# A decoder layer on one core: cross-attention values in three packed row blocks instead of one block per batch element

**Trace summary.** How to read it: one execution, slowest core, us unless ns; L and a number is a source line. 1 busy time by engine, 2 the same in 40 slices (tenths; PEclk the granted TensorE clock), 3 DMA queues, 4 the chain that set the end, 5 groups by cost and what they waited for, 6 DMA issues and landing times. The chain is left out here.

```text
span 1481.8 us, 38330 instructions
## 1 busy us (share of the span) xinstructions
PE 1446.6 (98%) x14177; PEld 1219.8 (82%) x14177; DVE 1042.0 (70%) x2450; ACT 1056.3 (71%) x2130; POOL 442.1 (30%) x331
## 2 busy tenths in 40 slices
PE   8999999999999999999979999999999999999996
PEld 6788888888888888888858888888888888888885
DVE  5777676767666767677757777777777777777763
ACT  6776766676667676667647777787777877777773
POOL 2222222222222222222224443323334343343411
PEclk9999999999999999999989999999999999999998
DMA  7200000000000000000000000000000000000000
GB/s 230 70 2 0 0 0 0 0 0 0 0 0 0 0 0 0 0 0 0 2 1 1 2 7 7 7 7 7 7 0 7 7 7 7 7 7 0 7 8 15
DMA packets 21020, 15.66 MB, mean 11 GB/s; under 512 B 1339, under 2 KB 18683, under 8 KB 20987
## 3 DMA queue, kind: packets, MB, share of 16 engines
q1 hardware_dynamic: 20827, 15.18, 3.6%
q10 hardware_dynamic: 160, 0.03, 0.0%
HBM read 11.01 MB, written 4.19 MB: 10 GB/s over the span
## 5 line engine op out<-in xcount | busy, mean ns | idle before, releaser
L674 POOL TENSOR_TENSOR a_fq<-a_e_q,a_r_q 128x512 f32<-128x512 f32 x128 | 164.5, 1285 | 540.1 <-ACT a_e_q L556 540.1
L912 POOL TENSOR_TENSOR b_e<-b_e,b_rsum 128x1232 f32<-128x1232 f32 x64 | 144.0, 2251 | 452.1 <-DVE b_rsum L1295 452.1
L553 ACT ACTIVATE a_r_q<-PS 128x512 f32<-128x512 f32 x128 | 76.7, 599 | 220.0 <-PE PS L337 220.0
L729 DVE TENSOR_TENSOR a_ot_lo<-PS,a_ot_hi 128x512 fp32r<-128x512 f32 x128 | 88.5, 691 | 182.3 <-ACT a_ot_hi L575 182.3
L712 DVE TENSOR_TENSOR a_am<-PS,causal 128x512 f32<-128x512 f32 x256 | 164.1, 682 | 9.6 <-PE PS L412 8.9
L412 PEld LDWEIGHTS PS<-a_fq,a_fk 64*128 64x128 f32 x2048 | 124.6, 187 | 40.4 <-issue 40.4
L412 PE MATMUL PS<-a_fq,a_fk 64*128 64x128 f32 x2048 | 149.1, 285 | 0.1
L423 PE MATMUL PS<-a_v,a_am 128*64 128x65 f32 x4096 | 147.6, 225 | 0.2 <-DVE a_on L724 0.2
L1149 ACT ACTIVATE b_e<-PS 128x308 f32<-128x308 f32 x256 | 104.7, 427 | 60.4 <-PE PS L936 60.4
L1273 DVE TENSOR_TENSOR b_g_lo<-PS,b_g_hi 128x308 fp32r<-128x308 f32 x256 | 113.4, 477 | 43.0 <-ACT b_g_hi L1121 39.3
L423 PEld LDWEIGHTS PS<-a_v,a_am 128*64 128x64 f32 x4096 | 129.8, 138 | 15.9 <-DVE a_on L724 0.5
(11 more groups left out here) (191 smaller groups left out, 3647.4 us busy)
## 6 DMA issues: line engine op xcount, KB each, us to landing
out_x<-X SPq DMA_DIRECT2D x16, 256.0 KB, 2.3
CX<-in_ctx SPq DMA_DIRECT2D x1, 2464.0 KB
X<-in_x SPq DMA_DIRECT2D x1, 768.0 KB, 9.0
rawv<-in_L_attn_Wq SPq DMA_DIRECT2D x1, 512.0 KB, 4.0
rawo<-in_L_attn_Wk SPq DMA_DIRECT2D x1, 512.0 KB, 5.7
CX<-in_L_attn_Wv SPq DMA_DIRECT2D x1, 512.0 KB, 6.7
CX<-in_L_xattn_Wq SPq DMA_DIRECT2D x1, 512.0 KB, 7.5
CX<-in_L_xattn_Wkv SPq DMA_DIRECT2D x1, 512.0 KB, 8.1
```

The lines of the kernel that those rows point to most:

```text
L674: pool.tensor_tensor(fq[:, p % 2], e_q[:], r_q[:], ALU.add).then_inc(fq_done, 1)
L912: pool.tensor_tensor(rows, rows, rsum[:].broadcast_to([128, GB * QH, C]), ALU.mult)\
```

**Timings so far.**

| what | before |
|---|---|
| time, median of 3 | 1483.35 us |
| the profiled execution's own time, and its span | 1483.56 us, 1481.8 us |
| TensorE (PE) busy | 1446.6 us, 98% |
| ScalarE (ACT) busy | 1056.3 us, 71% |
| VectorE (DVE) busy | 1042.0 us, 70% |
| 0 to 26 us (start): PE busy, DMA share | 19.07 us, 0.95 |
| 26 to 790 us (first stage): PE busy | 754.25 of 764 us |
| 790 to 1470 us (second stage): PE busy | 670.18 of 680 us |
| 1470 to 1482 us (end): PE busy | 3.05 of 12 us |

**Computes.**

```python
def reference(x, ctx_1024, L0_attn_Wq, ..., L0_ffn_weight):
    # _L0_attn_ref: causal linear attention, 16 heads of 64, feature map elu(. @ proj) + 1
    x = x + _L0_attn_ref(_layernorm(x, axis=-1), Wq, Wk, Wv, Wo, proj)
    # _L0_xattn_ref: 16 heads of 64 over the 77 context rows
    #   lat, ctx = layernorm(latents, ...), layernorm(context, ...)
    #   q = lat @ Wq;  k, v = split(ctx @ Wkv)
    #   attn = softmax(clip(q k^T * D**-0.5, -11, 11));  (attn v) @ Wo + bo
    x = x + _L0_xattn_ref(_layernorm(x, axis=-1), ctx_1024, ...)
    # _L0_ffn_ref: x @ sign(weight)^T
    x = x + _L0_ffn_ref(_layernorm(x, axis=-1), weight)
    return x
```

**Change tried.** In the second stage the 308 context rows of a group (4 x 77) are cut into three blocks of 103, 103 and 102 rows, and one value product is made for each block and half: six a group. ScalarE copies each result to a new tile `v_rows`, and SyncE starts DMAs that move the rows to their places in `v2`, six of them a half. Where a block crosses from one batch element to the next it is moved in two parts. The value matmuls wait for these DMAs (`v_in`). Further, the transposes of the next context stand ahead of the scores of step 2, the output projection stands between the transposed probabilities in steps 0 and 2, and the next group's latent transposes stand ahead of the second half of the value matmuls of step 3. At the kernel's start the transposes of x and the split of its halves come earlier, ahead of work on the weights.

```diff
@@ start of the first stage, TensorE
                     w_transposes(3)
+                    xt_transposes(0, None)
                     with_proj(1)
-                    xt_transposes(0, None)
                     with_proj(2)
-                    with_proj(3)
...
                     k_step(0, 0, xtn_hi, xtn_lo)
+                    with_proj(3)
                     v_half(2, 0, xtn_hi, xtn_lo, None)
@@ start of the first stage, VectorE
                     ln_variance(dve, 0)
+                    ln_apply(dve, 0, 0)
                     low_part(0)
-                    ln_apply(dve, 0, 0)
+                    xt_lo_evac(1)
                     low_part(1)
                     low_split(dve, split_a[0:1], 0)
-                    xt_lo_evac(1)
@@ second stage
+            NV = 3
+            v_cut = [-(-GC * j // NV) for j in range(NV + 1)]
+            VR = max(v_cut[j + 1] - v_cut[j] for j in range(NV))
+            v_rows = bsb("b_v_rows", [VR, 2, NV, HALF])
+
+            def v_segments(j):
+                t, found = v_cut[j], []
+                while t < v_cut[j + 1]:
+                    n = min(v_cut[j + 1], (t // C + 1) * C) - t
+                    found.append((t - v_cut[j], t // C, t % C, n))
+                    t += n
+                return found
+
+            V_MOVES = 16 * sum(len(v_segments(j)) for j in range(NV))
@@ SyncE
+                    def move(half, j, staged, n):
+                        sp.wait_ge(staged, n)
+                        for r, b, c, k in v_segments(j):
+                            sp.dma_start(v2[c:c + k, b, half * NP:(half + 1) * NP, :],
+                                         v_rows[r:r + k, half, j, :].rearrange("r (h d) -> r h d", d=HD))\
+                              .then_inc(v_in[half], 16)
+                    def group(g, first, last):
+                        def at(kind):
+                            return m_use(g, first, last, kind) + 1
+                        move(0, 2, misc2, at("v0"))
+                        move(1, 0, misc2, at("v1"))
+                        move(1, 1, vb_ev, 2 * g + 1)
+                        move(1, 2, misc2, at("v2"))
+                        if not last:
+                            move(0, 0, vb_ev, 2 * g + 2)
+                        if not first:
+                            store(g - 1, m_use(g, first, last, "ff"))
+                        if not last:
+                            move(0, 1, misc2, at("v3"))
@@ TensorE, v_step
-                        s, c = slice(b * C, (b + 1) * C), slice(half * HALF, (half + 1) * HALF)
-                        three(PS[0:C, P_VB if i is None else P_MISC, :], hi[:, s], lo[:, s], wv2_hi[:, c], wv2_lo[:, c]).then_inc(v2_mm, 1)
+                        s, c = slice(v_cut[j], v_cut[j + 1]), slice(half * HALF, (half + 1) * HALF)
+                        three(PS[0:v_cut[j + 1] - v_cut[j], P_VB if i is None else P_MISC, :], hi[:, s], lo[:, s],
+                              wv2_hi[:, c], wv2_lo[:, c]).then_inc(v2_mm, 1)
@@ TensorE, a step of a group
-                            if not (first and q < 2):
-                                if q == 2 and not first:
-                                    pe.wait_ge(acc2_ev, g)
+                            if q == 2 and not last:
+                                ct_transposes(g + 2, at("ct"))
+                            if q % 2 and not (first and q < 2):
                                 wo_step((q - 2) % NQ, u - 1)
...
                             scores(q, u, (2, 3), first and q < 2)
-                            if q == 2 and not last:
-                                ct_transposes(g + 2, at("ct"))
...
-                            if q < 3:
-                                v_turn(0)
+                            if q == 1:
+                                v_step(0, 1, ct_hi, ct_lo, at("v1"))
+                            if q % 2 == 0 and not (first and q < 2):
+                                if q == 2 and not first:
+                                    pe.wait_ge(acc2_ev, g)
+                                wo_step((q - 2) % NQ, u - 1)
                             if previous:
                                 pt_part((q - 1) % NQ, u - 1, (2, 3), first and q == 1)
                                 if q == 1:
-                                    pe.wait_ge(misc2, at("v0") + 1)
+                                    pe.wait_ge(v_in[0], V_MOVES * (g + 1))
                                 if q == 3:
-                                    pe.wait_ge(misc2, at("v2") + 1)
+                                    pe.wait_ge(v_in[1], V_MOVES * (g + 1))
                                 pe.wait_ge(s_ev, GB * (u + 1))
                                 pv_part((q - 1) % NQ, u - 1, (0, 1))
                             if q == 3 and not first:
                                 ffn(at("ft"), at("ff"))
+                            if q == 3 and not last:
+                                pe.wait_ge(pt_ev, GB * u)
+                                lt_transposes(g + 2)
                             if previous:
                                 pv_part((q - 1) % NQ, u - 1, (2, 3))
                             if q == 3 and not last:
-                                v_turn(0)
-                                lt_transposes(g + 2)
-                            v_turn(1)
+                                v_step(0, 0, ctn_hi, ctn_lo, None)
+                                v_step(1, 0, ctn_hi, ctn_lo, at("v3"))
+                            if q == 0:
+                                v_step(2, 0, ct_hi, ct_lo, at("v0"))
+                            if q == 1:
+                                v_step(1, 1, ct_hi, ct_lo, None)
+                            if q == 2:
+                                v_step(2, 1, ct_hi, ct_lo, at("v2"))
@@ ScalarE, v_ev
-                        copy(v2[:, b, half * NP:(half + 1) * NP, :],
-                             PS[0:C, bank, :].rearrange("c (h d) -> c h d", d=HD), done)
+                        r = slice(0, v_cut[j + 1] - v_cut[j])
+                        copy(v_rows[r, half, j, :], PS[r, bank, :], done)
@@ VectorE, a step of a group
-                            if q == 0:
-                                lat_lo_step(g + 1)
...
+                            if q == 2 and not last:
+                                ct_lo_step(g + 2)
                             exp_sums(u, q)
-                            if q == 2 and not last:
-                                ct_lo_step(g + 2)
                             if q == 3 and not first:
                                 last_residual(g - 1, g)
+                            if q == 3 and not last:
+                                lat_lo_step(g + 2)
```

More of the change, by code:

```diff
@@ L631, in _ @@
                     copy_transposed(3)
+                    xt_hi_evac(1)
                     high_part(1)
                     high_split(act, split_a[0:1])
-                    xt_hi_evac(1)
+                    exp_q_step(0, True)
                     high_part(2)
-                    exp_q_step(0, True)
-                    high_part(3)
                     v_evac(0, 0, 1, v_bank(0, None))
                     exp_k_step(0, True)
+                    high_part(3)
                     v_evac(1, 0, 2, v_bank(1, None))
@@ L864, in decoder_layer @@
             vb_ev = bsem("vb_ev")
+            v_in = [bsem(f"v_in{half}") for half in range(2)]
             res_done = bsem("res_done")
@@ L891, in store @@
                           .then_inc(x_out, 16)
-                    with sp.Fori(0, NG - 2) as g:
-                        store(g, 7 * g + m_use(1, False, False, "ff"))
-                    store(NG - 2, m_use(NG - 1, False, True, "ff"))
+                    def move(half, j, staged, n):
[17 more added lines that the diff above has]
+                            move(0, 1, misc2, at("v3"))
+                    move(0, 0, misc2, 2)
+                    move(0, 1, misc2, 3)
+                    group(0, True, False)
+                    with sp.Fori(1, NG - 1) as g:
+                        group(g, False, False)
+                    group(NG - 1, False, True)
                     store(NG - 1, M_END + 1)
@@ L944, in g_heads, with v_step @@
                             three(PS[:, P_G + i % 2, 0:GC], m_hi[:, h, :], m_lo[:, h, :], hi[:], lo[:]).then_inc(g_mm, 1)
-                    def v_step(b, half, hi, lo, i):
+                    def v_step(j, half, hi, lo, i):
                         if i is not None:
                             pe.wait_ge(misc2, i)
-                        s, c = slice(b * C, (b + 1) * C), slice(half * HALF, (half + 1) * HALF)
-                        three(PS[0:C, P_VB if i is None else P_MISC, :], hi[:, s], lo[:, s], wv2_hi[:, c], wv2_lo[:, c]).then_inc(v2_mm, 1)
+                        s, c = slice(v_cut[j], v_cut[j + 1]), slice(half * HALF, (half + 1) * HALF)
+                        three(PS[0:v_cut[j + 1] - v_cut[j], P_VB if i is None else P_MISC, :], hi[:, s], lo[:, s],
```

(53 more changed lines are left out.)

**After the run.** Run time went down by 1.0%.

The kernel after took 1468.57 us (median of 4 runs, 1468.08 to 1469.39), the kernel before beside it 1483.68 us (1483.33 to 1484.15). The ratio is 0.9897, with a 95% interval of 0.9881 to 0.9913: 15.1 us faster, where 28.4 us had been forecast (1483.35 - 1455).

What follows compares the result with a forecast made beforehand. The prediction took TensorE to set the time in the second stage. From 1483.35 us it took 24.3 for products, 4.7 for a wait and 1 at the start, and added 2 for new waits: 1455 us, range 1449 to 1464.

Steps and rivals of the forecast that it cites:

- 24.3 us for 32 products less: Second stage: eight value products a group become six in 16 groups, 32 fewer at 0.76 us each, saving 24.3 us.
- 4.7 us for a wait: Second stage: TensorE's 0.3 us wait for the next context's low half, 15 times, should go, since its transposes precede step 2's scores.
- 1 us at the start: Kernel start: reordering the work there may give about 1 us.
- 2 us given back: Steps 0 and 2: less time to empty banks without the projection ahead; moved lat transposes return about half in step 0; 2 us.
- TensorE sets the time: Second stage: TensorE is busy 670.18 of 680 us, so shortening its instruction stream shortens the kernel nearly one for one.
- A product with 103 rows costs what one with 77 costs: Value products: time goes by the three matmuls' 512 columns, so 103 result rows cost what 77 cost, 0.76 us.
- The moves are off the path: Second stage: copy and move take about 4 us, within the 7.3 us before the value matmuls need the product.
- The way to a slower kernel that was named: Moves queue and land in 9.0 us, 2.5 us late twice in each of 16 groups: near 1535 us; slower, chance 0.04.

**Why the prediction was right about the side and wrong about the size.**

The forecast was 1455 us, from 24.3 us for 32 products less, 4.7 us for a wait, 1 us at the start, and 2 us given back. The kernel took 1468.6 us, 13.6 us more.

**The main cause of what is missing is VectorE's subtraction `lat_lo` running beside GpSimd.** It makes the low half of the next group's latent. The change moved the next latent's transposes ahead, and with them `lat_lo` from the beginning of step 0 to the end of step 3, where GpSimd is normalising the probabilities (2.25 us). There it takes 1.78 us instead of 0.69 us. `ot_lo`, the low half of what the value matmuls made, starts after it, and the scores of step 0 wait for `ot_lo`, which empties their banks. With the single edit that GpSimd starts only when `lat_lo` is written, `lat_lo` took 0.69 us again, the wait vanished, and the kernel went from 1468.57 to 1459.16 us: 9.4 of the 13.6 us. That is 14 steps 0 shorter by 0.67 us. In one group of the kernel after, GpSimd was done before `lat_lo` began; there `lat_lo` took 0.69 us without any edit, and step 0 took 9.60 us, as with the edit (9.59).

The Trainium skill has this under "SBUF — State Buffer", section "Who interferes with whom": "A DVE instruction with two SBUF inputs contends with a GpSimd instruction that reads SBUF", and the later one is blocked until the earlier is through. The traces agree: `lat_lo` has both inputs in SBUF and ends 0.55 us after GpSimd's work does, while `ot_lo`, with one input in PSUM, took 1.27 us for two beside GpSimd and 1.28 us for two without it.

Point by point:

- *TensorE sets the time, so a shorter instruction stream shortens the kernel nearly one for one.* Half right. It held in step 2, which went from 10.88 to 9.67 us. In step 0 a product of 0.76 us went, and the step grew from 9.96 to 10.26 us. A busy share of 98% does not say how much time the other engines had left.
- *A product with 103 rows costs what one with 77 costs, 0.76 us.* Right: 0.77 us.
- *The wait for the next context's low half goes, 4.7 us.* Right. It too had been a subtraction beside GpSimd: that instruction took 1.8 us before and 0.47 us after, in the median of 16.
- *The moves are off the path.* Right: no wait of TensorE names a DMA. When they landed is not shown. The way to a slower kernel that was named, moves that land 9 us after their issue and hold TensorE twice a group (1535 us), did not occur.
- *New waits in steps 0 and 2, of which the latent's transposes, moved ahead, return about half in step 0; 2 us in all.* **This is the step that failed.** The place, step 0, was right; in step 2 no new wait came. The term was 2 us and measured about 15 us: 1.06 us in each of 14 groups and 0.40 us in one. The transposes that were to return time brought the larger part of it, the 9.4 us of `lat_lo` beside GpSimd. The reason given, that the output projection no longer stands ahead of the scores and leaves ScalarE and VectorE less time to empty the banks, was not the main one: put back alone, the projection left the kernel at 1468.65 us, since it reads the same `ot_lo`. It holds for the smaller part. With GpSimd made to wait, step 0 still had 0.39 us too much (9.59 us against 9.96 less one product, 9.20 us), 15 x 0.39 = 5.9 us, most of it in TensorE's wait for VectorE to empty a bank of the keys. That alone is more than the 2 us allowed.
- *The start gives about 1 us.* Not borne out. With the start put back alone the kernel took 1469.31 us (1468.77 to 1470.02), which can't be told from the kernel after (1468.57 us, 1468.08 to 1469.39), and in the two traces the last group's step 0 begins within 0.1 us of the same time.

What is left, about 4 us between 1459.16 and 1455, is of the size of these 5.9 us less the 2 us allowed. With the projection put back too, step 0 fell to 9.20 us, but step 1 rose by 0.32 us and the kernel took 1458.41 us. There the projection of step 1 waits 0.20 us for `ot_lo`. So in either order TensorE waits tenths at the border of two steps for an instruction of VectorE, which itself had waited for ScalarE (0.38 us and 1.52 us). What would give the 4 us back was not tried.

**What to carry to other kernels.**

Before moving an instruction of VectorE in time, look at what GpSimd does in its new place, and at whether its inputs are both in SBUF: the trace of before showed the price already, in a subtraction of the same kind that took 1.8 us beside GpSimd where it takes 0.47 us alone. When filler work of a busy engine is removed, ask of each wait behind it how long its producers have been done, and of each filler that is to take its place whether it reads the same thing. Where two engines collide, a wait that keeps back the one with time to spare can be worth more than a reorder.

**What the runs showed of the hardware.**

In both pairs seen here the instruction that began second became longer. GpSimd's normalisation, begun first, took 2.25 us beside `lat_lo` as well as without it, while `lat_lo` went from 0.69 to 1.78 us. In the kernel before, GpSimd's next instruction, on 128x4 elements, began while VectorE was still in the context's subtraction; it took 1.24 us in the median of 16, and 1.01 us in the kernel after, where it has no such neighbour. In SBUF-to-SBUF moves of 50 to 154 KB, 192 of them, the queue issued one in about 0.77 us (the median), and they took a DMA share of 0.11 between 800 and 1460 us; no wait of TensorE or ScalarE in the second stage of the kernel after names them.
